# Four rows of a normalisation and one exponential moved to ScalarE, with new places for the small stages

### What does this kernel compute?

```python
x = x + attn(_layernorm(x), W_qkv, b_qkv, W_proj, b_proj)   # 16 heads, causal, exact softmax
n = _layernorm(x)                                           # the second norm
logits = n @ Wg
top_vals, top_idx = jax.lax.top_k(logits, 2)
gate_score = jax.nn.softmax(top_vals)                       # the second gate over the first is exp(difference)
for e in range(8):
    hdn = _layernorm(n, ln_w[e], ln_b[e])
    y = gelu(hdn @ fc1_w[e] + fc1_b[e]) @ fc2_w[e] + fc2_b[e]
    out = out + y * comb[:, e:e + 1]
x = x + out
```

### What was edited?

`z`, the rows of the second norm, is made by ACT as `xt * rstd + shift` in four activations per batch instead of four DVE tensor_scalar operations, for all batches but the last; DVE makes the 128x4 tile `shift` = -mean * rstd in a stage of its own (`r_shift`), which now also holds the `ratio` operation. The second gate's exponential moves from POOL (`e ** diff`) to ACT (`Exp`) for the first six batches. The tables get other ticks: `FRONT`, `SPLIT`, `FIRST_HALF` and `SECOND_HALF` for every next batch, `BACK` and `ROUTE` for the first six, while batches 6 and 7 (counted from 0) keep the old ones as `LAST_BACK` and `LAST_ROUTE`.

```diff
@@ -33,20 +33,25 @@
 PV_LAG = 7
 
 
-FRONT = {"ln_stats": 1, "ln_agg": 3, "xnT": 8, "q": 10, "k": 15, "v": 31}
+FRONT = {"ln_stats": 0, "ln_agg": 2, "xnT": 9, "q": 11, "k": 15, "v": 32}
 APPLY = (6, 6, 6, 6)
-SPLIT = ((11, 12, 16, 18), (17, 18, 26, 29))
-FIRST_HALF = ((15, 20, 22), (19, 28, 31))
-SECOND_HALF = ((29, 30, 31), (32, 33, 34))
+SPLIT = ((13, 14, 17, 22), (16, 19, 28, 31))
+FIRST_HALF = ((15, 19, 25), (19, 23, 30))
+SECOND_HALF = ((33, 39, 38), (24, 40, 31))
 GROUP = {"max_parts": 11, "maxT": 17}
-BACK = {"residual": 40, "o_load": 45, "o_invert": 56, "o_spread": 61, "o_scale": 65,
+BACK = {"residual": 38, "o_load": 50, "o_invert": 57, "o_spread": 58, "o_scale": 65, "proj": 68}
+LAST_BACK = {"residual": 40, "o_load": 45, "o_invert": 56, "o_spread": 61, "o_scale": 65,
         "proj": 68}
-ROUTE = (("r_stats", 102), ("r_agg", 105), ("r_root", 105), ("r_z", 109), ("zT", 112), ("gate", 114), ("r_top", 118),
+ROUTE = (("r_stats", 102), ("r_agg", 103), ("r_root", 103), ("r_shift", 108), ("r_z", 109),
+         ("zT", 111), ("gate", 114), ("r_top", 115), ("r_exp", 116), ("r_copy", 124),
+         ("r_comb", 117), ("rank", 123))
+LAST_ROUTE = (("r_stats", 102), ("r_agg", 105), ("r_root", 105), ("r_shift", 109), ("r_z", 109), ("zT", 112), ("gate", 114), ("r_top", 118),
          ("r_exp", 119), ("r_copy", 114), ("r_comb", 122), ("rank", 124))
-DISPATCH, DISPATCH_STEP = 123, 3
+DISPATCH = 123
+DISPATCH_STEP = 3
 BY_SCALAR = (("stack", 0, 0, 1, 0), ("stack", 0, 0, 2, 0), ("stack", 0, 1, 2, 0))
 SOONER = {(6, "o_invert"): 8, (6, "o_spread"): 8, (6, "o_scale"): 8, (6, "proj"): 8, (6, "r_stats"): 8,
-          (6, "r_agg"): 10, (6, "r_root"): 8, (6, "r_z"): 8, (6, "zT"): 3, (6, "gate"): 3,
+          (6, "r_agg"): 10, (6, "r_root"): 8, (6, "r_shift"): 8, (6, "r_z"): 8, (6, "zT"): 3, (6, "gate"): 3,
           (6, "r_top"): 3, (6, "r_exp"): 3, (6, "r_copy"): 3, (6, "r_comb"): 6}
 TABLE = ("t_count", "t_span", "t_owner", "t_expert", "t_row")
 SLOTS = 6
...
@@ -107,11 +112,12 @@
         at(n + LAG + UNITS + PV_LAG, "pv_out", g)
         at(n + LAG + UNITS + PV_LAG, "o_store", g)
         if g % NG == NG - 1:
-            for name in BACK:
-                at(n + BACK[name] - SOONER.get((g // NG, name), 0), name, g // NG)
+            back = BACK if g // NG < EARLY_BATCHES else LAST_BACK
+            for name in back:
+                at(n + back[name] - SOONER.get((g // NG, name), 0), name, g // NG)
     for b in range(B):
         n = NG * UNITS * b
-        for name, m in ROUTE:
+        for name, m in ROUTE if b < EARLY_BATCHES else LAST_ROUTE:
             at(n + m - SOONER.get((b, name), 0), name, b)
         for i in range(2 * NT):
             at(n + DISPATCH + DISPATCH_STEP * i - SOONER.get((b, "dispatch"), 0), "dispatch", b, i)
...
@@ -828,6 +836,22 @@
                 act.activation(v1[:, b % 2, :, :, 0:D], misc[:, :].rearrange("p (n h d) -> p n h d", h=H, d=D), ACT.Copy)\
                    .then_inc(s_free, 1)
 
+            def make_z(b):
+                if b == B - 1:
+                    return
+                wait(act, s_shift, b + 1)
+                wait(act, s_disp[b % 2], 16 * 2 * NT * (b // 2))
+                for n in range(NT):
+                    last = act.activation(z[:, b % 2, 0, n, 0:C], xt[:, NT * b + n, :], ACT.Identity,
+                                          scale=rstd_two[:, 0, n:n + 1], bias=shift[:, n:n + 1])
+                last.then_inc(s_z, 1)
+
+            def second_gate(b):
+                if b >= EARLY_BATCHES:
+                    return
+                wait(act, s_diff, b + 1)
+                act.activation(second[:, :], diff[:, :], ACT.Exp).then_inc(s_second, 1)
+
             def copy_z(b):
                 wait(act, s_z, b + 1)
                 act.activation(z[:, b % 2, 1, :, 0:C], z[:, b % 2, 0, :, 0:C], ACT.Copy).then_inc(s_copy, 1)
...
@@ -858,7 +882,7 @@
             walk({"warm": warm, "y_load": load_y, "xnT": turn_xn, "v": put_v, "q": lambda b: biased(b, 0, "q"), "k": lambda b: biased(b, 1, "k"),
                   "split": split, "stack": stack_up, "pass2": pass2, "pv_out": pv_out,
                   "zT": lambda b: copy_misc(("zT", b), zT[:, :]),
-                  "r_copy": copy_z, "turn_z": turn_z, "fc1": fc1})
+                  "r_z": make_z, "r_exp": second_gate, "r_copy": copy_z, "turn_z": turn_z, "fc1": fc1})
 
 
         @block.vector
...
@@ -977,11 +1001,18 @@
                 wait(dve, s_free, misc_no[("proj", b)] + 1)
                 variance(xt[:, NT * b:NT * b + NT, :])
 
+            def find_shift(b):
+                wait(dve, s_rtwo, b + 1)
+                dve.tensor_tensor(ratio[:, :], var_two[:, 0, :], rstd_two[:, 0, :], ALU.mult).then_inc(s_ratio, 1)
+                wait(dve, s_z, b)
+                dve.scalar_tensor_tensor(shift[:, :], mean_var[:, :, 0], -1.0, rstd_two[:, 0, :], ALU.mult, ALU.mult)\
+                   .then_inc(s_shift, 1)
+
             def make_z(b):
-                wait(dve, s_rtwo, b + 1)
+                if b < B - 1:
+                    return
                 wait(dve, s_disp[b % 2], 16 * 2 * NT * (b // 2))
                 normalise(z[:, b % 2, 0, :, 0:C], xt[:, NT * b:NT * b + NT, :], rstd_two[:, 0, :]).then_inc(s_z, 1)
-                dve.tensor_tensor(ratio[:, :], var_two[:, 0, :], rstd_two[:, 0, :], ALU.mult).then_inc(s_ratio, 1)
 
             def gate(b):
                 wait_filled(dve, ("gate", b))
...
@@ -1143,7 +1174,7 @@
 
             walk({"init_stacks": init_stacks, "y_load": sum_y, "ln_stats": ln_stats, "ln_agg": aggregate, "ln_apply": ln_apply, "split": split, "bias": bias,
                   "pass1": pass1, "maxT": turn_max, "o_invert": invert, "o_scale": scale_o, "proj": project_out,
-                  "r_stats": stats1, "r_agg": aggregate_two, "r_z": make_z, "gate": gate, "r_top": top_two,
+                  "r_stats": stats1, "r_agg": aggregate_two, "r_shift": find_shift, "r_z": make_z, "gate": gate, "r_top": top_two,
                   "r_comb": combine, "rank": put_places, "t_count": count_tiles, "t_span": span_tiles,
                   "t_owner": own_tiles, "t_expert": name_experts, "t_row": name_rows, "fc2": fc2, "turn_y": turn_y})
 
...
@@ -1193,8 +1224,9 @@
 
             def second_gate(b):
 
-                if b == 0:
-                    pool.wait_ge(s_masks, 1)
+                if b < EARLY_BATCHES:
+                    return
+                pool.wait_ge(s_masks, 1)
                 wait(pool, s_diff, b + 1)
                 pool.tensor_tensor(second[:, :], euler[:, :], diff[:, :], ALU.pow).then_inc(s_second, 1)
 
```

More of the change, by code:

```diff
@@ L180, in build @@
             7: {"o_load": -1, "o_invert": 3, "o_spread": 4, "o_scale": 10, "proj": 12, "r_stats": 13, "r_agg": 13, "r_root": 13,
-                "r_z": 16, "zT": 18, "gate": 20, "r_top": 21, "r_exp": 22, "r_copy": 19, "r_comb": 24, "rank": 25,
+                "r_shift": 16, "r_z": 16, "zT": 18, "gate": 20, "r_top": 21, "r_exp": 22, "r_copy": 19, "r_comb": 24, "rank": 25,
                 "dispatch": 26}}
@@ L275, in build @@
         ratio = sb("ratio", [P, NT])
+        shift = sb("shift", [P, NT])
         z = sb("z", [P, 2, 2, NT, ROW])
@@ L384, in build @@
         s_ratio = sem("s_ratio")
+        s_shift = sem("s_shift")
         s_diff, s_second, s_comb = sem("s_diff"), sem("s_second"), sem("s_comb")
```

### Where does the old version spend its time?

The page is one execution under the profiler, slowest core; times in us unless marked ns, Lnnn a source line. Parts: engine busy times, 40 slices in busy tenths (PEclk is TensorE's granted clock), DMA queues, the critical chain, the costliest instruction groups (busy, mean ns, idle before and its releaser), DMA issues.

```text
span 537.1 us, 11808 instructions
## 1 busy us (share of the span) xinstructions
PE 467.1 (87%) x3296; PEld 273.6 (51%) x3296; DVE 372.5 (69%) x1316; ACT 323.1 (60%) x662; POOL 366.2 (68%) x712
## 2 busy tenths in 40 slices
PE   3479999998898898899999898979999999999920
PEld 1234444444443444354345344336788888888920
DVE  4588877889898988988988988774354632222326
ACT  2137786776676676587677666666454555646610
POOL 5956576577886896898698786695756765555520
PEclk9999999999999999999999999999999999999975
DMA  2323134124233223323322421216894597665449
GB/s 64 90 60 106 64 95 126 60 81 119 89 90 100 93 86 104 107 63 107 120 75 76 130 67 42 83 57 214 289 307 153 191 323 238 193 212 174 153 153 323
DMA packets 52726, 70.83 MB, mean 132 GB/s; under 512 B 11063, under 2 KB 38430, under 8 KB 52662
## 3 DMA queue, kind: packets, MB, share of 16 engines
q1 hardware_dynamic: 47478, 59.19, 36.2%
q0 software_dynamic: 4320, 8.53, 4.4%
q10 hardware_dynamic: 864, 2.36, 1.2%
HBM read 36.49 MB, written 20.94 MB: 107 GB/s over the span
## 4 chain that ended last, share of the span: by engine, by line
PE 52%; DVE 19%; issue 9%; POOL 7%; DMA 5%; SPq 5%; ACT 1%; ACTq 0%; POOLq 0%; DVEq 0%
PE acc_bank L753 10%; PE slots L744 10%; PE slots L653 7%; PE acc_bank L685 7%; PE slots L670 5%; SPq L501 4%; DVE masked L948 3%; PE misc L621 3%; POOL z_dram L1243 3%; POOL probs L1260 2%; DVE z L901 2%; DVE row_max L942 2%; DMA y_in<-y_dram 2%; PE slots L649 2%; PE misc L607 2%
## 5 line engine op out<-in xcount | busy, mean ns | idle before, releaser
L816 ACT ACTIVATE probs<-slots 128x512 f32<-128x512 f32 (+1 forms) x352 | 185.6, 561 | 85.8 <-PE slots L670 82.5
L948 DVE CUSTOM_DVE_ANT_0 masked<-slots,causal_row 128x512 bf16<-128x512 f32 (+1 forms) x256 | 148.8, 614 | 20.0 <-PE slots L653 19.9
L1260 POOL TENSOR_SCALAR_AFFINE_SELECT probs<-probs 128x128 f32<-128x128 f32 (+2 forms) x352 | 116.1, 351 | 41.2 <-ACT probs L816 37.4
L653 PE MATMUL slots<-stack_k,stack_q 125*128 125x256 bf16 (+3 forms) x512 | 128.3, 307 | 17.7 <-DVE row_max L948 7.4
L670 PE MATMUL slots<-stack_q,stack_k 128*128 128x256 bf16 (+3 forms) x512 | 125.7, 301 | 3.0 <-DVE row_max L942 1.5
L1290 POOL DMA_INDIRECT y_dram<-y,z_in x71 | 69.7, 981 | 52.1 <-DVE y L1134 37.9
L846 ACT ACTIVATE hidden<-slots,w_in 128x256 f32<-128x256 f32 (+1 forms) x156 | 62.6, 454 | 59.7 <-PE slots L744 59.7
L685 PE MATMUL acc_bank<-probs,v 128*32 128x512 f32 (+3 forms) x1024 | 95.7, 446 | 3.2 <-POOL probs L1260 3.2
L653 PEld LDWEIGHTS slots<-stack_k,stack_q 125*128 125x128 bf16 x512 | 48.3, 99 | 93.7 <-DVE row_max L948 49.8
L1243 POOL DMA_INDIRECT z_dram<-z,pos x64 | 63.5, 992 | 32.1 <-DVE pos L1042 17.7
L942 DVE TENSOR_REDUCE row_max<-slots 128x2 f32<-128x512 f32 (+1 forms) x96 | 63.4, 688 | 13.6 <-PE slots L653 12.7
(11 more groups left out here) (169 smaller groups left out, 519.3 us busy)
## 6 DMA issues: line engine op xcount, KB each, us to landing
w_in<-in_wpack SPq DMA_DIRECT2D x39, 516.0 KB, 3.7
o_dram<-oT SPq DMA_DIRECT2D x32, 256.0 KB, 2.3
stack_k<-parts SPq DMA_DIRECT2D x95, 64.0 KB
stack_q<-parts SPq DMA_DIRECT2D x93, 64.0 KB
z_in<-z_dram SPq DMA_DIRECT2D x32, 132.0 KB, 4.4
xt<-in_x SPq DMA_DIRECT2D x8, 256.0 KB, 3.4
onT<-o_dram SPq DMA_DIRECT2D x8, 256.0 KB
o_inv<-inv_dram SPq DMA_DIRECT2D x8, 256.0 KB
```

Source lines behind the costliest of these rows:

```text
L653: mm = pe.matmul(cols[:, i, :], q[0:K1, hh, blk * P:blk * P + P], k[0:K1, hh, 0:w], start=len(heads) == 1, stop=True, skip_group_check=True)
L816: act.activation(probs_of(n), columns(n, slot), ACT.Exp, scale=SCALE).then_inc(s_exp, 1)
L948: dve.tensor_tensor_reduce(out=masked[:, n % MASKED, 0:w], in0=slots[:, slot, 0:w], in1=causal_row[:, T - w:T], scale=1.0, scalar=NEG, op0 ...
L1260: pool.affine_select(out=diag, in_=diag, compare_op=ALU.is_ge, fill=0.0, base=0, pattern=[[0, len(heads)], [1, P]], channel_multiplier=-1) ...
```

### How long did it take before?

| what | value |
|---|---|
| time, median of 3 (lowest to highest) | 539.72 us (538.59 to 540.07) |
| profiled execution, its time / its span | 539.16 us / 537.1 us |
| PE busy | 467.1 us (87%) |
| DVE busy | 372.5 us (69%) |
| POOL busy | 366.2 us (68%) |
| ACT busy | 323.1 us (60%) |
| PE busy of 52.00 us, 104 to 156 us | 48.30 us |
| DVE busy of the same | 45.80 us |
| granted clock, mean of the run | 0.978 |

### Faster or slower?

New time over old: 1.0115, so slower.

The changed kernel takes 546.48 us (median of nine runs, 543.51 to 547.13); the kernel before, run beside it, 539.75 us. The ratio is 1.0115 with a 95% interval of 1.0095 to 1.0134: slower by about 6.7 us, where 535 us had been forecast. One execution of the kernel before gave 1569 us; the medians and the ratio are not moved by it. The profiled execution took 547.18 us, its span is 545.4 us.

A forecast was written before the change was run, and what follows sets the result against it. The prediction saw no attention engine saturated alone, PE having most work and 20 to 22 us of idling to give back. Of 11 us of z on the chain it counted 5: 539.7 - 5 = 534.7, say 535 us, range 530 to 541.

The forecast's parts named there:

- seven small operations for the shift: On DVE in the attention: what it gets in place of the rows of z, estimated at under 2 us.
- the 13.6 us that the move was to save: On DVE: the rows of z it loses, 28 operations of 545 ns, 13.6 us.
- Nothing sure for the other ticks: Attention schedule: no sure gain counted beyond 5 us; earlier rank stage shortens POOL's wait for positions, later ones trade waits.
- The z block leaves the chain: DVE's z block, about 2.2 us a batch, holds about 11 us of the chain; well under half expected as gain.
- The strongest way to the other side: ACT waits in order for shift and top-two difference, 1 to 1.5 us twice a batch: about 543 us; slower, chance 0.17.
- ScalarE at some 38 of 52 us: ACT in the attention: gains 7.5 us of activations and about 1.5 us of exponentials, yet stays least loaded.
- the 6 us of powers that GpSimd lost: On POOL: six powers of 1016 ns leave, 6.1 us; POOL has slack, part of it already idle.
- its shorter wait for the positions: On POOL: the earlier rank stage lets it wait less for its positions; no size given.

### Why was the prediction wrong?

**The main cause.** The moved stage and the new ticks put small VectorE operations next to GpSimd's 128x512 tensor_tensors, which hold them: four operations on 128x4 and 128x8 tiles, 0.15 to 0.17 us by themselves, take 1.37, 1.90, 1.14 and 1.13 us in a batch, each to the end of GpSimd's work (in four or five of the eight batches). VectorE, freed of 13.7 us of z, is busy 4.4 us longer. With three of those meetings gone and the fourth shorter, by ticks alone (and batch 6's z on VectorE), the kernel took 532.4 us, against 543.2 us with the meetings; with only k's first subtraction moved from tick 19 to 21, out of the way of `ratio`, 538.5 us. A batch took 43.1 us before, 43.6 us in the changed kernel, 42.7 us with one meeting gone and 41.5 us with the four displaced. The one meeting that is shown to cost by itself is that of `ratio`, since z hangs on it. Busy time is not the price: with both moves and all the old ticks VectorE was busy for 367.5 us instead of 376.9, and the kernel took 553.6 us; there the shift itself was held for 1.2 us in front of z.

**The step that failed.** The prediction priced what VectorE gets in place of z as "seven small operations for the shift, by my estimate under 2 us". The shift took 1.4 us, but `ratio`, the 128x4 product moved in front of it, rose from 2.5 to 8.7 us in all, var_two from 3.1 to 8.1, diff from 1.3 to 6.2 and the copy of the ids from 1.5 to 6.2. Operations were priced by their size, not by what runs beside them. The sign of this stood in the trace before: the z operations took 0.545 us in the mean at the same size where those of the first norm took 0.344 us, because in five batches one of the four took 1.20 us beside a GpSimd tensor_tensor, and in the next 1.07 us beside diagonal cuts and a cast, while the shortest took 0.33. So about 5 of the 13.6 us that the move was to save were waiting and no work, and `ratio` itself already took 0.36 us there instead of 0.15.

**"Nothing sure for the other ticks."** Wrong, and not small. Both moves with all the old ticks took 553.6 us, the new ticks without the moves 550.1 us (two executions at 546.5 and two at 553.7), both together 546.5 us. With or without the moves the new ticks gain 2.0 us between the first two of a batch's four groups of heads, and lose more between the others. A tick's worth depends on the stage that stands at it.

**The z block leaves the chain.** Only its engine left: 2% of the chain was z on VectorE and 2% is z on ScalarE. Ready in 2.06 us before, the rows need 3.66 us after, as the shift, held by the meeting, and four activations, one every 0.4 us (0.27 us had been estimated), follow one another. TensorE waits 8.4 us for them instead of 1.3; with the one subtraction moved it is 3.8 us.

**The strongest way to the other side.** ScalarE's wait in order was named and put at 543 us. It was real but small in the steady batches (4.1 us for the shift and 3.0 us for the difference, in all, where 12 to 18 us had been counted), and large where it had not been looked for: batch 6, outside the six batches with new ticks, has its shift behind the making of the first expert table. ScalarE waited 4.11 us with exponentials behind it, TensorE stood 1.66 us more right after a wait of 2.14 us that it had before too (2.44), and its granted clock was 0.50 for 12 us. With that batch's z on VectorE the kernel took 543.2 us, 3.3 us less. How much of the 3.3 is the stall and how much the clock was not separated.

**Not seen: SyncE's order.** The write of k's second part at tick 23, ahead of its split at 28, holds the queue, and the row maxima with it. With it at 28 (again with batch 6's z on VectorE) the kernel took 539.8 us, 3.4 us less.

**What was right.** ScalarE at some 38 of 52 us (38.0 to 38.3) and still the least loaded, the 6 us of powers that GpSimd lost (its busy time fell by 4.2 us), and its shorter wait for the positions (15.3 to 5.2 us). The change may have a gain in it: one by one, batch 6's z back on VectorE gives 3.3, SyncE's order 3.4 and the one meeting 4.7 us, 11.4 us in sum where the loss is 6.7. By the ratios to the kernel before, run beside each, they are 3.2, 2.8 and 3.8 us, each uncertain by 1.5 to 2 us, and 9.8 in sum. Whether the three add up was not run. Nor was it measured what each of the other three displaced meetings is worth; together they gave 6.1 us more (5.1 with an uncertainty of 3.6 by the ratios), and their ticks change the order of other stages too, so that this part is not shown to be the meetings'.

### What carries over to other kernels?

Before moving or adding a small VectorE operation, look at what GpSimd runs at that moment, not at the operation's size: one held op in front of a chain of engines can cost most of its hold (here 1.0 us of a batch for a hold of 1.7 us). When an operation's mean is far above its shortest instance, compare its end with the ends on GpSimd; if they agree to 0.1 us, shift one of the two by a tick or two, and begin with one that a chain hangs on. A stage that is moved to another engine brings its waits into that engine's order, so it is checked at each place where it runs, the odd batches at the end above all, and an in-order DMA queue is checked for a write that stands before its data.

### What did the runs show of the hardware?

- Each of the four held operations began while GpSimd was already at work and ended within 0.05 us of the end of a GpSimd operation, which is the blocking that the section "Who interferes with whom" of the page "SBUF — State Buffer" of the Trainium skill tells of. Diagonal cuts hold too, and not the tensor_tensors alone: in the kernel before, `ratio` began 0.05 to 0.07 us into a cut in each of the first five batches, took 0.36 us, and ended within 0.02 us of that cut's end; beside a cut that ended 0.06 us before it, it took 0.15 us (in the kernel with four meetings displaced, at 196.32 us).
- A held operation is not always let in when the GpSimd operation that it met ends. In the changed kernel `ratio` began at 199.80 us in a cut that ended at 199.94, and stood through the tensor_tensor (to 201.07) and two more cuts, ending at 201.70 us; in the kernel before it passed at the end of the first cut. What decides this is open.
- The hold falls on one-input operations too: the tensor_scalar of var_two and the int32 copy of the ids, 128x4 and 128x8, were held for 1.2 and 1.0 us, and a 128x128 tensor_scalar of z for 0.9 us in the kernel before.
- A short idle stretch was followed by a longer slow one: TensorE was busy for 1.26 us of 4, and then ran 12 us at 0.50. Its two waits before that came to 1.4 us more than in the kernel before (2.14 and 1.66 against 2.44); the eight gate matmuls (1.88 us instead of 1.06) and the first eight expert matmuls (3.28 instead of 1.97) alone took 2.1 us more. In the kernel with SyncE's write moved the profile shows the clock at 0.50 from 360 to 372 us again, with batch 6's z on VectorE, so putting that z back does not always keep the clock up. The mean granted clock of an execution lay between 0.952 and 0.972 in the changed kernel and between 0.957 and 0.975 with batch 6's z on VectorE.
